# Attention scores summed on VectorE alone, the residual added inside PSUM, and a new order of the first stage

**Trace summary.** How to read it: one execution, slowest core, us unless ns; L and a number is a source line. 1 busy time by engine, 2 the same in 40 slices (tenths; PEclk the granted TensorE clock), 3 DMA queues, 4 the chain that set the end, 5 groups by cost and what they waited for, 6 DMA issues and landing times.

```text
span 733.7 us, 13227 instructions
## 1 busy us (share of the span) xinstructions
PE 666.2 (91%) x3896; PEld 538.8 (73%) x3896; DVE 549.8 (75%) x1386; ACT 445.5 (61%) x1402; POOL 511.4 (70%) x294
## 2 busy tenths in 40 slices
PE   5889999999999999999999998407999999999991
PEld 2567787787777778778777876306888988988881
DVE  2998999999999999999999998503454554654540
ACT  1546777777777777777777775703554555555440
POOL 3445548888888888888888796571666675675635
PEclk9989999999999999999999999856999999999996
DMA  7980012222221222211101100102547556556334
GB/s 219 341 274 1 30 43 76 74 97 73 74 95 67 93 77 74 95 52 46 59 30 30 31 29 8 52 2 88 124 88 145 130 118 119 141 131 90 58 35 53
DMA packets 57822, 63.47 MB, mean 87 GB/s; under 512 B 7433, under 2 KB 53614, under 8 KB 57760
## 3 DMA queue, kind: packets, MB, share of 16 engines
q1 hardware_dynamic: 42400, 45.66, 19.3%
q0 software_dynamic: 15360, 17.08, 13.5%
HBM read 27.57 MB, written 43.78 MB: 97 GB/s over the span
## 4 chain that ended last, share of the span: by engine, by line
PE 82%; DVE 8%; issue 4%; POOL 3%; DMA 2%; ACT 1%; SPq 0%; POOLq 0%; DVEq 0%; ACTq 0%
PE bank_a L736 14%; PE bank_qk L701 13%; PE bank_qk L818 9%; PE bank_wo L750 7%; PE bank_v L709 7%; PE bank_wo L829 5%; PE bank_v L818 5%; PE bank_a L818 4%; PE bank_a L829 4%; PE bank_a L742 4%; PE bank_s L717 3%; DVE s_part L932 2%; PE bank_t L692 2%; DVE qk_dve L926 2%; POOL slot_table L405 1%
## 5 line engine op out<-in xcount | busy, mean ns | idle before, releaser
L225 POOL TENSOR_TENSOR v_prod<-w_att,v_sb 128x2048 f32<-128x2048 f32 x62 | 232.3, 3747 | 83.1 <-DVE w_att L963 47.4
L405 POOL DMA_INDIRECT slot_table<-rows,g_slot x128 | 130.1, 1016 | 39.5 <-issue 31.7
L442 POOL DMA_INDIRECT out_dram<-y_sb,e_tok x64 | 99.7, 1557 | 65.0 <-ACT y_sb L625 50.5
L736 PE MATMUL bank_a<-ident,v_prod 128*128 128x128 f32 x1024 | 124.2, 275 | 5.3 <-DVE aT_n L970 5.3
L736 PEld LDWEIGHTS bank_a<-ident,v_prod 128*128 128x128 f32 x1024 | 117.3, 142 | 13.2 <-issue 5.5
L701 PE MATMUL bank_qk<-wqkv,xT 128*128 128x512 f32 x256 | 120.5, 593 | 1.4 <-DVE wqkv L873 1.4
L926 DVE TENSOR_TENSOR qk_dve<-bank_qk,k_sb 128x1536 f32<-128x1536 f32 x64 | 111.9, 1748 | 0.0
L932 DVE TENSOR_REDUCE s_part<-qk_dve 128x128 f32<-128x1536 f32 x64 | 111.8, 1747 | 0.0
L750 PEld LDWEIGHTS bank_wo<-wo_aug,aT_n 128*128 128x128 f32 x256 | 48.4, 191 | 35.2 <-issue 24.4
L750 PE MATMUL bank_wo<-wo_aug,aT_n 128*128 128x265 f32 x256 | 68.7, 391 | 2.7 <-DVE x_ring L975 2.6
L701 PEld LDWEIGHTS bank_qk<-wqkv,xT 128*128 128x128 f32 x256 | 43.7, 190 | 37.4 <-issue 30.6
...
## 6 DMA issues: line engine op xcount, KB each, us to landing
...
slot_table<-rows,g_slot POOLq DMA_INDIRECT x128, 2.5
out_dram<-fill SPq DMA_DIRECT2D x1, 1024.0 KB, 13.4
```

The source lines that it names most:

```text
L225: eng.tensor_tensor(v_prod[b][:, :, :].rearrange("p m (n e) -> p m n e", n=H), w_att[b][:, :, :].rearrange("p n m -> p m n").unsqueeze(3). ...
L405: pool.indirect_dma_start(out=table, out_offset=bass.IndirectOffsetOnAxis(ap=g_slot[gb][:, j, k:k + 1], axis=0), in_=rows[:, r, :], in_off ...
L442: pool.indirect_dma_start(out=out, out_offset=bass.IndirectOffsetOnAxis(ap=e_tok[n % 2][:, k:k + 1], axis=0), in_=y_sb[n % 2][:, k, :], in ...
L736: last = nc.tensor.matmul(bank_a[b][:, k * P:(k + 1) * P], v_prod[b][:, m, k * P:(k + 1) * P], ident[:, :], is_transpose=True, start=(m == ...
```

**Old kernel.**

| what | value |
|---|---|
| median of 3 runs (lowest to highest) | 734.85 us (734.85 to 737.51) |
| the profiled execution's own time | 735.65 us |
| its span, first to last instruction | 733.7 us |
| PE busy | 666.2 us (91%), 3896 matmuls |
| DVE busy | 549.8 us (75%) |
| ACT busy | 445.5 us (61%) |
| POOL busy | 511.4 us (70%) |
| mean granted TensorE clock | 0.962 |

**Computes.**

```python
x = x + attn(_layernorm(x), Wq, Wk, Wv, Wo, lambdas, ln_w, ln_b)
x = x + ffn(_layernorm(x), w_gate, c_fc, c_proj)
# attn, for each token on its own (8 heads, two score sets, 16 values each):
q, k = _rotary(h @ Wq), _rotary(h @ Wk)         # two sets each: q1, q2, k1, k2
scores = jnp.einsum('bsnd,bsmd->bsnm', q, k) / HEAD_DIM ** 0.25
a = softmax(scores1) @ v - lam * softmax(scores2) @ v     # 8 x 8 heads, v = h @ Wv
a = a * rsqrt(mean(a * a) + EPS) * ln_w + ln_b
return (a * (1.0 - LAMBDA_INIT)).reshape(b, s, E) @ Wo
# ffn: softmax gate, two of eight experts per token, 1024 places per expert,
# silu(a) * g between two matrices, weighted sum back to the token
```

**Patch.** What is computed stays the same. The code of the first stage is written anew:

- **Scores.** DVE multiplies all 16 depths in one instruction (`qk_prod`, 2048 products) and sums them in one, into PSUM (`scores` in `bank_s`). PE's six transposes for the scores and ACT's copy between them go. `centre_weights` becomes two instructions, since the columns of q and k need no reordering.
- **Residual.** `out_project` now adds x itself: bias, two transposes of `xT` on top in `bank_wo`, then Wo. DVE's `attention_added` goes; ACT copies `bank_wo` to `x_ring` instead (`copy_x1`, two instructions). `xT` is kept in ten buffers for it, and ln_w is folded into a scaled Wo (`wo_s`).
- **Reciprocal.** `p_rec` moves from DVE to ACT as a logarithm and an exponential (`prob_reciprocal`), which also carries the first layer norm's factor of v, so `copy_v` is a plain copy and `roots` gets one more small instruction (`half_ln`).
- **Gate.** Two copies to `rows` per group move from DVE to ACT (`row_tokens`, `row_experts`), DVE gets one more addition (`g_both`), and several small operands move from SBUF to PSUM. The last eight tiles form four groups of two.
- **Orders.** Every `step` is written in another order with other lags; POOL scatters at lag 11 and ahead of `head_products`. The rings of x and of rows are longer (20 and 12).
- **Start.** SP loads Wq and Wk first, with a semaphore of their own, then one tile of x, then Wv and the gate, then the other tiles.

```diff
-RING = 16
-ROWS = 8
+RING = 20
+ROWS = 12
+XT = 10
+GROUPS = (4,) * 14 + (2,) * 4
...
+        in_s = bank_s[:, :, :].rearrange("p b q -> p (b q)")
+        scores = [in_s[:, b * P:(b + 1) * P] for b in two]
+        g_max = [in_s[:, at:at + GROUP] for at in (392, 396)]
+        g_count = [in_s[:, at:at + NEXP] for at in (408, 416)]
...
+            load_weights(0, wq, wqk_loaded)
+            load_weights(1, wk, wqk_loaded)
+            sp.dma_start(x_ring[:, 0, 0:E], xv[:, 0, :]).then_inc(x_first, 16)
+            load_weights(2, wv, wv_loaded)
...
+            def step(i):
+                if live(i - 11):
+                    scatter(i - 11)
+                if 0 <= i < LAST_V:
+                    head_products(pool, i)
...
-            def copy_sT(t, b):
-                past(act, sT_done, t)
-                past(act, scores_back, t, 2)
-                nc.scalar.copy(sT_sb[b][:, :], bank_s[:, 0, :]).then_inc(sT_copied, 1)
...
+                nc.scalar.activation(half_ln[:, s:s + 1], stat_ln[:, s, 0:1], ACT.Copy, scale=-0.5)
...
+            def prob_reciprocal(t):
+
+                b, s = t % 2, (t - LN2_LATER) % RING
+                past(act, psum_ready, t)
+                nc.scalar.activation(p_ln[b][:, :], p_sum[b][:, :], ACT.Ln).then_inc(psum_log, 1)
+                past(act, psum_log, t)
+                past(act, pnorm_ready, t, 2)
+                nc.scalar.activation(p_rec[b][:, :], p_ln[b][:, :], ACT.Exp, bias=half_ln[:, s:s + 1], scale=-1.0).then_inc(prec_ready, 1)
...
+            def copy_x1(t):
+                u = t % RING
+                past(act, wo_done, t)
+                past(act, aux_copied, t)
+                nc.scalar.activation(x_ring[:, u, E + NEXP:E + AUX], bank_wo[:, E + NEXP:E + AUX], ACT.Identity, bias=aux_x[:, u, NEXP:AUX])
+                nc.scalar.copy(x_ring[:, u, 0:E + NEXP], bank_wo[:, 0:E + NEXP]).then_inc(x1_ready, 1)
...
+            def row_tokens(g):
+                n, r = GROUPS[g], FIRST[g] % ROWS
+                past(act, xn2_ready, LAST[g])
+                nc.scalar.copy(rows[:, r:r + n, COL_TOK], tok_all[:, FIRST[g]:FIRST[g] + n]).then_inc(gtokens_ready, 1)
...
+                nc.tensor.matmul(bank_wo[:, 0:E + AUX], ones[:, :], bias_parts[:, :], start=True, stop=False, skip_group_check=True)
+                past(pe, xT_copied, t)
+                for k in range(2):
+                    nc.tensor.matmul(bank_wo[:, k * P:(k + 1) * P], xT[t % XT][:, k, :], ident[:, :], is_transpose=True,
+                                     start=False, stop=False, skip_group_check=True)
...
-            def attention_added(t, u):
-                past(dve, wo_done, t)
-                nc.vector.tensor_tensor(x_ring[:, u, 0:E + AUX], bank_wo[:, 0:E + AUX], x_ring[:, u, 0:E + AUX], ALU.add).then_inc(x1_ready, 1)
...
+                nc.vector.tensor_tensor(qk_prod[b][:, :].rearrange("p (n m f) -> p n m f", n=H, m=H), q4, k4,
                                         ALU.mult).then_inc(qk_multiplied, 1)
...
+            def score_sum(t):
+                b = t % 2
                 past(dve, qk_multiplied, t)
...
+                past(dve, ssub_ready, t, 2)
+                nc.vector.tensor_reduce(scores[b].rearrange("p (c s) -> p s c", c=2),
+                                        qk_prod[b][:, :].rearrange("p (s c d) -> p s c d", c=2, d=D), AX_X,
+                                        ALU.add).then_inc(scores_ready, 1)
```

More of the change, by code:

```diff
@@ L23 @@
 GROUP = 4
-RING = 16
-ROWS = 8
-D_DVE = 12
-D_PE = D - D_DVE
-Q_DVE = H * 2 * D_DVE
-AUX = NEXP + 1
+RING = 20
+ROWS = 12
+XT = 10
+SLOT_BUFS = 8
+AUX = NEXP + 1
+GROUPS = (4,) * 14 + (2,) * 4
+LAST = [sum(GROUPS[:g + 1]) - 1 for g in range(len(GROUPS))]
+FIRST = [LAST[g] + 1 - n for g, n in enumerate(GROUPS)]
+LN2_LATER = 4
+SLOTS_BEFORE_X = 11
 XW = E + AUX + 1
@@ L114, in build_block @@
             stat_ln = one("stat_ln", [P, RING, 2])
-            rstd = one("rstd", [P, RING, 2])
             rstd_sq = one("rstd_sq", [P, RING])
+            half_ln = one("half_ln", [P, RING])
+            rstd = one("rstd", [P, RING])
             neg_mr = one("neg_mr", [P, RING])
+            aux_x = one("aux_x", [P, RING, AUX])
             sq_junk = one("sq_junk", [P, 2, E])
-            xT = pair("xT", [P, 2, P])
+            xT = [one(f"xT{b}", [P, 2, P]) for b in range(XT)]
             k_sb, v_sb = pair("k_sb", [P, E]), pair("v_sb", [P, E])
-            qk_dve = pair("qk_dve", [P, H * H * 2 * D_DVE])
-            qk_pe = pair("qk_pe", [P, D_PE, 2 * H * H])
-            s_part = pair("s_part", [P, 2 * H * H])
-            sT_sb = pair("sT_sb", [P, P])
+            qk_prod = pair("qk_prod", [P, H * H * 2 * D])
             s_max = pair("s_max", [P, 2 * H])
@@ L127, in build_block @@
             probs = pair("probs", [P, 2 * H, H])
-            p_sum, p_rec = pair("p_sum", [P, 2 * H]), pair("p_rec", [P, 2 * H])
+            p_sum, p_ln, p_rec = pair("p_sum", [P, 2 * H]), pair("p_ln", [P, 2 * H]), pair("p_rec", [P, 2 * H])
             p_norm = pair("p_norm", [P, 2, H * H])
@@ L148, in build_block @@
             g_sel = pair("g_sel", [P, GROUP, 2, NEXP])
-            g_slotf, g_slot = pair("g_slotf", [P, GROUP, 2]), pair("g_slot", [P, GROUP, 2], I32)
+            g_slot = [one(f"g_slot{b}", [P, GROUP, 2], I32) for b in range(SLOT_BUFS)]
         xe = [sb(f"xe{b}", [P, CB, ROW]) for b in two]
@@ L581, in step @@
[L581 to L589 removed]
+                if i == 5:
+                    scale_wo()
+                if live(i - 6):
+                    rms_a(i - 6)
+                if live(i - 7):
+                    copy_x1(i - 7)
@@ L745, in out_project @@
                 past(pe, an_ready, t)
-                past(pe, x1_ready, t, 1)
-                if isinstance(t, int) and t == 0:
-                    pe.wait_ge(bias_ready, 1)
                 for k in range(2):
-                    nc.tensor.matmul(bank_wo[:, 0:E + AUX], aT_n[b][:, k * P:(k + 1) * P], wo_aug[:, k, :], start=(k == 0), stop=False)
-                nc.tensor.matmul(bank_wo[:, 0:E + AUX], ones[:, :], bias_parts[:, :], start=False, stop=True).then_inc(wo_done, 1)
-            def positions(g, gb, i):
+                    last = nc.tensor.matmul(bank_wo[:, 0:E + AUX], aT_n[b][:, k * P:(k + 1) * P], wo_s[:, k, :], start=False, stop=(k == 1),
+                                            skip_group_check=True)
@@ L754, in positions @@
+                last.then_inc(wo_done, 1)
+            def positions(g):
+                n, gb = GROUPS[g], g % 2
+                slots = slots_ps[:, 0:n, :]
                 past(pe, gmask_ready, g)
                 past(pe, before_ready, g, 1)
-                upto(pe, xT_copied, i)
-                nc.tensor.matmul(slots_ps, tri[:, :], g_mask[gb][:, :, :], start=True, stop=False)
-                nc.tensor.matmul(slots_ps, ones[:, :], g_before[gb][:, :].unsqueeze(1).to_broadcast([P, GROUP, NEXP]),
+                past(pe, xT_copied, min(LAST[g] + SLOTS_BEFORE_X - 1, NT - 1))
+                nc.tensor.matmul(slots, tri[:, :], g_mask[gb][:, 0:n, :], start=True, stop=False)
+                nc.tensor.matmul(slots, ones[:, :], g_before[gb][:, :].unsqueeze(1).to_broadcast([P, n, NEXP]),
@@ new lines, in step @@
+                if closes(i - 8):
+                    slot_over(group_of(i - 8))
+                if live(i - 1):
+                    prob_sum(i - 1)
+                if closes(i - 8):
+                    slot_pushed(group_of(i - 8))
+                if closes(i - 6):
+                    gate_subtract(group_of(i - 6))
+                if live(i):
+                    score_sum(i)
+                if i == 3:
+                    bias_split()
+                if i == 0:
+                    numbers_of_experts()
```

696 lines of the change are left out of this document (350 added, 346 removed).

**Effect.** Run time went down by 5.2%.

The changed kernel takes 696.95 us (median of 4 runs, 695.95 to 700.21) against 735.01 us before: a ratio of 0.948, 95% interval 0.9445 to 0.9519. Forecast were 703.0 (694 to 718). The profiled execution is the shortest of the four, 695.95 us with a span of 694.1.

A forecast was written before the change was run, and what follows sets the result against it. PE and DVE were taken to hold the pace at 6.770 us a tile. Forecast: 60.3 start + 56 x 6.44 + 3.75 + 36.2 tail + 241.0 second stage = 701.9, plus 1.95, less 0.8: 703.0 us, range 694 to 718.

The forecast's parts named there:

- the rhythm: First stage's steady 56 tiles: from 6.770 to 6.44 us a tile, a gain of 18.5 us.
- PE's floor: PE per tile: four fewer transposes save 0.44 us, leaving 6.23, or 6.34 with the four-tile positions.
- DVE's sum: DVE per tile: 5.79 us of instructions plus 0.65 of gate gives 6.44, 0.10 above PE, so DVE becomes the bound.
- The price of PSUM operands: DVE's gate: the skill's table would add 0.10 us a tile, 5.5 in all; the forecast added nothing, following the trace.
- DVE's waits: DVE waiting for ACT's exponential and reciprocal: costed at nothing, with 2.2 us of cover each from DVE's long instructions.
- Rival B: Engines couple: late exponential or p_rec stops DVE, 6.55 to 6.77 us a tile, 721.5 us at 6.77; chance 0.22.
- ACT: ACT's busy time per tile rises from 5.01 to 5.9 us, 92% of 6.44; upper price 6.80.
- rival D: ACT becomes the bound at upper price 6.8 plus 0.5 of waits: 7.3 us a tile, 751 us, slower; chance 0.06.
- POOL: POOL's v_prod and two scatters take 6.34 us a tile, staying under DVE with slack of 0.10.
- Rival C: POOL and DVE hold each other through two-SBUF-operand instructions: 7.0 us a tile, 734.4 us, no change; chance 0.05.
- The start: Up to the sixth v_prod: loading Wq and Wk first gains 1.5 us, to 60.3; bounds 0 and 3.
- The tail: After POOL's last v_prod: 26 scatters, 33.3 us, plus 1.9 held and 1.0 waiting, 36.2 instead of 48.0.

The follow-up runs named there:

- both edits together: Changed kernel without the two residual transposes of xT on PE and without s_max on DVE (maximum not subtracted): 687.95 us, against 696.95 for the changed kernel.

**Why the prediction was right, step by step, and what it missed.**

The range held the time, and the mechanism was in the main the one forecast: PE shed 0.44 a tile, DVE rose to a bound, ACT took what they shed without becoming one, and the tail lost four scatters and most of its waits. One sign was wrong: DVE was to be the bound alone, with PE idle by 0.1 a tile; the two came out equal and PE has no idle time. And the time came near the range's low end, 3 above the 694: the rhythm stands at its lower bound (6.34), and the start's gain of 4.2 lies beyond its bounds (0 to 3). The median came 6.0 under the forecast: 5.3 from the rhythm and 2.7 from the start, less 1.8 by which the median of the runs lies above this profiled execution where I had put it below, and 0.2 in the tail.

*PE's floor*, 6.34: 6.345. Right.

*DVE's sum*, 6.44: 6.345, the term that was mis-sized. Without the gate I had 5.79, measured 5.71. Of the 0.08, most is one row: I carried `aT_n` over at its old 0.40, although the change itself, in folding ln_w into Wo, takes the scalar operand out of it and makes it another instruction, with a pitch of 0.33. Putting the old form back cost 0.054 a tile, 3 of the 5.3 us. The two long instructions, 2.20 and 2.19 by pitch, give another 0.02. The gate, 2.6, came out at 2.54. I had listed the fold as part of the residual, and not asked what it leaves of the instruction it was folded out of.

*The price of PSUM operands*: the 5.5 us by the Trainium skill's table ("VectorE: DVE Perf Modes", section "The TRN2 errata — SBUF-src ops pay a fixed extra latency per instruction") didn't come. The gate, with its operands moved to PSUM, takes 2.54 for four tiles, where the sum had 2.6 without that price and 3.0 with it.

*DVE's waits*, costed at nothing: none between 60 and 410 us. Rival B didn't come.

*ACT*, 5.9 a tile, 92%: 53.37 / 60 x 6.346 = 5.64, 89%. The low end of its price was the right one; rival D didn't come, and the reciprocal's return to DVE shows that ACT is nobody's bound.

*POOL*, 6.34: where nothing held it, 6.23 to 6.25. Rival C's mechanism is in the traces, in both directions (the two scatters of 2.58 and 2.08 while DVE ran its `v_prod`, and the subtraction of 1.80), but not in the rhythm. There it had little occasion: from 60 to 400 us none of the 54 `p_norm` and 54 `w_att` of DVE started while POOL ran `v_prod`; the 46 and 38 that started during a scatter took 0.28, like the others, and all but one of the scatters 0.97 to 1.01. With both edits together there was occasion: there 31 of 55 `p_norm` started under a `v_prod`, and these took 0.41 on average. One reading of the forecast was wrong here: the scatter of before didn't end with DVE's `v_prod` but 0.85 behind it (451.62 against 450.77), as those of after do.

*The start*, 1.5: 4.2. At the first products 2.4, of which the order of loads is 1.43; my sum gave 1.6, because it had DVE's duties end at 14.57 and the vectors 0.5 later, where they ended at 14.33. The other 1.0 at the first products wasn't tested. By the traces, 0.4 of it stands already at PE's first matmul (8.09 in before, 7.74 with the old order of loads), and 0.5 comes with `centre_weights`: PE's first product to q and k started at 14.30 in before, behind the last of nine instructions of DVE, and at 13.42 there, behind the first of two. The other 1.8 of the 4.2 agree with the clock. In the profiled execution of before, PE idled from 46.8 to 50.2 and then ran at 0.50; in that of after, the idle time was 3.08 and the clock stayed at 1.00. From the first products to the sixth `v_prod` before took 45.10, the changed kernel 43.31 without the dip and 45.25 with it; what before would take without its dip no run shows. I had seen the dip, and taken it as part of the start that remains. In other executions of the changed kernel it does remain, and those are 3 to 5 us longer in the total; that the first profiled one had none was luck.

*The tail*, 36.2: 36.4. Right, with the split a little different: 33.3 for 26 scatters, 2.7 instead of 1.9 held, 0.5 instead of 1.0 waited.
